# First layer's attention: queries and keys projected once and stacked by DMA

**Trace summary.** How to read it: one execution, slowest core, us unless ns; L and a number is a source line. 1 busy time by engine, 2 the same in 40 slices (tenths; PEclk the granted TensorE clock), 3 DMA queues, 4 the chain that set the end, 5 groups by cost and what they waited for, 6 DMA issues and landing times.

```text
span 2364.5 us, 48601 instructions
## 1 busy us (share of the span) xinstructions
PE 2033.5 (86%) x13758; PEld 1522.2 (64%) x13758; DVE 1946.7 (82%) x4846; ACT 1215.9 (51%) x1950; POOL 668.3 (28%) x1019
## 2 busy tenths in 40 slices
PE   6117999999999997787998988989989889899897
PEld 6104666666666664665777777767767777777776
DVE  5776888888888885346999998998999989999997
ACT  3003555655556555333554655555556555556564
POOL 3012454455544555004031121130311211202110
PEclk9999999999999999898999999999999999999999
DMA  6000111110111100560000000000000000000000
GB/s 242 0 0 25 29 29 30 29 29 27 29 29 30 29 27 19 145 162 10 1 14 8 6 10 7 6 15 2 12 9 5 11 7 6 15 2 12 8 1 10
DMA packets 74098, 64.18 MB, mean 27 GB/s; under 512 B 8208, under 2 KB 70544, under 8 KB 73648
## 3 DMA queue, kind: packets, MB, share of 16 engines
q1 hardware_dynamic: 69744, 53.35, 7.9%
q0 software_dynamic: 4160, 8.53, 1.1%
HBM read 24.49 MB, written 20.58 MB: 19 GB/s over the span
## 4 chain that ended last, share of the span: by engine, by line
PE 21%; DVE 21%; issue 9%; ACT 2%; DVEq 1%; POOL 0%; ACTq 0%; POOLq 0%
DVE s_acc L1570 5%; PE s_ps_d L1904 5%; DVE s_gh L1549 3%; DVE s_fmax L1585 3%; PE s_ps_c L134 3%; PE s_ps_c L136 2%; PE s_ps_c L1822 2%; PE s_ps_c L135 2%; DVE s_cur L1638 1%; PE s_ps_u L134 1%; DVE s_feat L1587 1%; PE s_ps_d L1913 1%; PE s_ps_u L136 1%; PE s_ps_u L135 1%; ACT s_feat L1708 1%
## 5 line engine op out<-in xcount | busy, mean ns | idle before, releaser
L767 DVE TENSOR_REDUCE a_mx<-a_ps_a 128x2 f32<-128x512 f32 x512 | 334.7, 684 | 74.3 <-PE a_ps_a L925 72.2
L1697 ACT ACTIVATE s_h<-s_ps_u,pack 128x512 f32<-128x512 f32 x256 | 176.0, 687 | 279.5 <-PE s_ps_u L136 279.5
L1904 PEld LDWEIGHTS s_ps_d<-s_down,s_h 128*128 128x128 f32 x2048 | 263.2, 191 | 83.4 <-DVE s_acc L1570 57.4
L1904 PE MATMUL s_ps_d<-s_down,s_h 128*128 128x128 f32 x2048 | 277.0, 278 | 38.9 <-DVE s_acc L1570 38.9
L861 ACT ACTIVATE a_ex<-a_ps_s 128x1024 f32<-128x1024 f32 x256 | 261.4, 1022 | 8.9 <-PE a_ps_s L946 8.5
L1702 ACT ACTIVATE s_th<-s_ps_g,s_half_b 128x512 f32<-128x512 f32 x256 | 174.7, 683 | 170.6 <-PE s_ps_g L136 170.1
L925 PE MATMUL a_ps_a<-a_kz,a_qs 128*128 128x512 f32 x512 | 222.5, 466 | 35.5 <-ACT a_full L855 16.7
L1570 DVE SCALAR_TENSOR_TENSOR s_acc<-s_ps_d,s_w,s_acc 128x128 f32<-128x128 f32 x768 | 215.0, 342 | 0.7 <-PE s_ps_d L1904 0.7
L946 PE MATMUL a_ps_s<-a_qm,a_kz 128*128 128x256 f32 x1024 | 209.4, 326 | 0.0
L1549 DVE SCALAR_TENSOR_TENSOR s_gh<-s_ps_g,s_gate_b,s_h 128x512 f32<-128x512 f32 x256 | 190.4, 744 | 11.9 <-issue 11.6
L646 POOL CAST a_upper<-a_full 128x256 fp32r<-128x256 f32 x256 | 114.9, 449 | 297.8 <-ACT a_full L855 213.6
(11 more groups left out here) (339 smaller groups left out, 4585.8 us busy)
## 6 DMA issues: line engine op xcount, KB each, us to landing
a_kz<-a_ks SPq DMA_DIRECT2D x256, 64.0 KB, 2.0
slots_in<-n_zero SPq DMA_DIRECT2D x8, 736.0 KB, 19.3
e_xs<-slots_in SPq DMA_DIRECT2D x23, 256.0 KB, 2.9
e_w<-pack_dram SPq DMA_DIRECT2D x46, 128.0 KB, 2.3
slots_out<-e_y SPq DMA_DIRECT2D x23, 256.0 KB, 2.5
x<-x_dram SPq DMA_DIRECT2D x8, 512.0 KB, 4.3
out_dram<-s_res SPq DMA_DIRECT2D x16, 256.0 KB, 2.3
pack<-pack_dram SPq DMA_DIRECT2D x1, 2656.0 KB, 13.8
```

The lines of the kernel that those rows point to most:

```text
L767: dve.tensor_reduce(mx[:, r.par, t, 4 * g + 2 * jp:4 * g + 2 * jp + 2], ps_a[place % 2][:, :].rearrange("p (h k) -> p h k", h=2), AX.X, AL ...
L1697: act.activation(h[:, x % 2], ps_u[:, :], ACT.Identity, bias=step(x)[1]).then_inc(h_ready, 1)
L1904: last = pe.matmul(ps_d[:, tiles(t)], h2[:, x % 2, tiles(t)], down[:, step(x)[4], :], start=(x == 0 and t == 0) or x >= NS, stop=x >= NS, ...
```

**Timings so far.**

| what | value |
|---|---|
| median of 3 runs | 2367.09 us (2365.11 to 2368.47) |
| profiled execution, its own time | 2366.44 us |
| span of the profile | 2364.5 us |
| granted TensorE clock, mean over the span | 0.987 |
| TensorE busy, 500 to 580 us | 76.52 of 80 us |
| VectorE busy, 500 to 580 us | 67.29 of 80 us |
| ScalarE busy, 500 to 580 us | 47.74 of 80 us |
| GpSimd busy, 500 to 580 us | 40.26 of 80 us |
| DMA engines' mean busy share, 500 to 580 us | 0.11 |

**Reference program.**

```python
x = x + _pos_encoding(S, d, yellow)[None, :, :]
Q, K, V = (proj(Wq, bq), proj(Wk, bk), proj(Wv, bv))      # (x @ W.T + b), split into heads
logits = jnp.einsum('bhqd,bhkd->bhqk', Q, K) / scale
logits = logits * scale_matrix
attn = jax.nn.softmax(logits, axis=-1)
out = jnp.einsum('bhqk,bhkd->bhqd', attn, V) * (1.0 + yellow * eps_adaptive)
...
out = out @ Wo.T + bo
x = x + out                                               # and a layer norm
```

**Change tried.** The weights of keys and of queries are gathered once, at the start of the attention, into two 128x128 blocks without copies. A batch element has two projections, P0 (keys) and P1 (queries). Each is biased, rounded to its upper half by GpSimd, and its lower half is made by VectorE; the pair of halves is written to a DRAM buffer `stack` and read back by six DMAs, three for the keys and three for the queries, each of which fills every fourth partition of `a_ks` or `a_qs`. The rows of a head are thus interleaved (upper, lower, upper, spare) instead of in blocks of eight. The copies from `a_ks` to `a_kz` stay. USES spreads the rows as two in each slot. The constant rows of ones and the zeros are set once, and the biases are loaded by 32 small DMAs during the first norm.

```diff
-USES = [["P0", "R4", "R5"], ["P1", "V0", "V1", "R6", "R7"], ["P2", "R8", "R9", "R10"], ["P3", "R11", "R12"],
-        ["P4", "R13", "R14"], ["P5", "R15"], ["P6", "N0", "N1"], ["P7", "N2", "N3"]]
+USES = [["P0", "R4", "R5"], ["P1", "V0", "V1", "R6", "R7"], ["R8", "R9"], ["R10", "R11"],
+        ["R12", "R13"], ["R14", "R15"], ["N0", "N1"], ["N2", "N3"]]
...
             def upper_half(p, s):
-                pool.wait_ge(full_ready, 8 * p.n + s + 1 + BASE)
-                pool.wait_ge(split, 8 * p.n + s - 1 + BASE)
+                pool.wait_ge(full_ready, 2 * p.n + s + 1 + BASE)
+                pool.wait_ge(stacked[s], 16 * p.n + BASE)
                 carry_wait(core, pool)
-                pool.tensor_copy(upper[:, s % 2], full[:, s % 2]).then_inc(upper_ready, 1)
+                pool.tensor_copy(halves[:, s, 0], full[:, s]).then_inc(upper_ready, 1)
...
         def _(sp):
-            sp.wait_ge(kz_zero, 1 + G + BASE)
+            sp.wait_ge(kz_zero, 5 + G + BASE)
...
+            def write(n, u):
+                sp.wait_ge(split, 2 * n + u + 1 + BASE)
+                carry_wait(core, sp)
+                sp.dma_start(stack[u], halves[:, u].rearrange("p a k -> p (a k)").bitcast(F32)).then_inc(stacked[u], 16)
+
+            def read(n, u, out, which, done):
+                sp.wait_ge(stacked[u], 16 * n + 16 + BASE)
+                carry_wait(core, sp)
+                rows = stack[u].rearrange("(q g) (a k) -> a q g k", g=G, a=2)
+                for r, a in enumerate(which):
+                    sp.dma_start(out[r:P:4, :, :].bitcast(F32), rows[a]).then_inc(done, 16)
+
             with sp.Fori(0, BATCH // 2) as i:
                 for par in range(2):
                     n = 2 * i + par
+                    write(n, 0)
+                    write(n, 1)
+                    for pair in range(2):
+                        sp.wait_ge(kz_in[pair], 64 * n + BASE)
+                    read(n, 0, ks, (0, 1, 0), ks_in)
+                    sp.wait_ge(qm_ready, 2 * n - 2 + BASE)
+                    read(n, 1, qs[:, par], (0, 0, 1), qs_in)
+                    sp.wait_ge(ks_in, 48 * n + 48 + BASE)
                     for pair in range(2):
                         two = slice(2 * pair, 2 * pair + 2)
-                        sp.wait_ge(split, 8 * n + 2 * pair + 2 + BASE)
-                        carry_wait(core, sp)
                         sp.wait_ge(scored, 8 * n - 12 + 4 * pair + BASE)
...
-            def halve(p, s):
...
+            def lower_half(p, s):
+
+                dve.wait_ge(upper_ready, 2 * p.n + s + 1 + BASE)
+                dve.tensor_tensor(halves[:, s, 1], full[:, s], halves[:, s, 0].bitcast(F32), ALU.subtract).then_inc(split, 1)
...
-                if u == 0 and r:
-                    halve(r, 7)
...
-                if u >= 1 and p:
-                    halve(p, u - 1)
+                if u in (1, 2) and p:
+                    lower_half(p, u - 1)
...
             def project(p, s, ps):
-                g, w = s % 4, field(core, "wk" if s < 4 else "wq")
                 pe.wait_ge(xpt_ready, p.n + 1 + BASE)
-                pe.matmul(ps[:, 0:SEQ], w[:, g * P:(g + 1) * P], xpt[:, p.par], start=True, stop=True).then_inc(projected, 1)
+                pe.matmul(ps[:, 0:SEQ], wkq[:, s], xpt[:, p.par], start=True, stop=True).then_inc(projected, 1)
...
                 if s % 4 == 0:
-                    pe.wait_ge(split, 8 * r.n + 5 + g + BASE)
+                    pe.wait_ge(qs_in, 48 * r.n + 48 + BASE)
                     pe.wait_ge(kz_in[g // 2], 64 * r.n + 64 + BASE)
```

More of the change, by code:

```diff
@@ L174, in norm_block @@
         ps_l = [ctx.enter_context(nc.psum_tensor(f"n_ps_l{u}", [P, 512], F32)) for u in range(2)]
-        w_first, w_in = sem("n_w_first"), sem("n_w_in")
+        w_first, w_in, b_in = sem("n_w_first"), sem("n_w_in"), sem("n_b_in")
         x_in = [sem("n_x_in_even"), sem("n_x_in_odd")]
@@ L202, in _ @@
             sp.dma_start(core.pack[:, FIRST:PACK], pack_dram[:, FIRST:PACK]).then_inc(w_in, 16)
+            for name, to in (("bq", core.bq), ("bk", core.bk)):
+                for j in range(4):
+                    for g in range(4):
+                        at = PACK + COLUMN_0[name][0] + g
+                        sp.dma_start(to[32 * j + g:32 * j + 32:4, :],
+                                     pack_dram[32 * j:32 * j + HD, at:at + 1],
+                                     allow_slow_non_contiguous=True).then_inc(b_in, 16)
             sp.wait_ge(zero_ready, 1 + BASE)
@@ L208, in _ @@
             sp.wait_ge(w_in, 32 + BASE)
+            sp.wait_ge(b_in, 16 * 32 + BASE)
             sp.wait_ge(filled, 16 * FILLS + BASE)
@@ L525, in uses, with attention_block @@
     return [(x[0], int(x[1:]), start + k) for k, x in enumerate(here[u])], [x for slot in here for x in slot]
-def attention_block(nc, core, slots_in):
+def attention_block(nc, core, slots_in, stack):
     with ExitStack() as ctx:
@@ L547, in attention_block @@
         small = sb("a_small", [P, 16])
-        bq = sb("a_bq", [P, 4])
-        bk = sb("a_bk", [P, 4])
+        bq = sb("a_bq", [P, 1])
+        wkq = sb("a_wkq", [P, 2, P])
+        one_rows = sb("a_one_rows", [2, G * SEQ])
         gamma = sb("a_gamma", [P, P])
@@ L553, in attention_block @@
         full = sb("a_full", [P, 2, SEQ])
-        upper = sb("a_upper", [P, 2, SEQ], F32R)
+        halves = sb("a_halves", [P, 2, 2, SEQ], F32R)
         qs = sb("a_qs", [P, 2, G, SEQ], F32R)
@@ L581, in attention_block @@
         split, kz_in = sem("a_split"), [sem(f"a_kz_in{u}") for u in range(2)]
-        kz_zero = sem("a_kz_zero")
+        kz_zero, ks_ones, turned_w = sem("a_kz_zero"), sem("a_ks_ones"), sem("a_turned_w")
+        stacked, ks_in, qs_in = [sem("a_stacked_k"), sem("a_stacked_q")], sem("a_ks_in"), sem("a_qs_in")
         reduced, dve_set, zeroed = sem("a_reduced"), sem("a_dve_set"), sem("a_zeroed")
@@ L622, in _ @@
             c.link(pool.tensor_tensor(factor, small[:, 5:6], small[:, 4:5], ALU.mult))
-            c.link(pool.tensor_scalar(bq[:, :], field(core, "bq"), factor, None, ALU.mult))
-            c.link(pool.tensor_scalar(bk[:, :], field(core, "bk"), field(core, "ones_k"), None, ALU.add))
+            c.link(pool.tensor_scalar(bq[:, :], core.bq[:, :], factor, None, ALU.mult))
             c.link(pool.tensor_scalar(eps, blue, 1e-6, 1e-5, ALU.mult, ALU.add))
@@ L635, in start @@
             def start(q):
-                pool.wait_ge(projected, 8 * q.n - 8 + BASE)
+                pool.wait_ge(projected, 2 * q.n - 2 + BASE)
                 pool.wait_ge(v_made, 2 * q.n - 2 + BASE)
@@ L685, in slot @@
             def slot(u, t, b, r, p):
-                if p:
+                if p and u < 2:
                     upper_half(p, u)
@@ L712, in _ @@
         def _(sp):
-            sp.wait_ge(kz_zero, 1 + G + BASE)
+            sp.wait_ge(kz_zero, 5 + G + BASE)
+            for j in range(4):
+                sp.dma_start(ks[32 * j + 3:32 * j + 8:4, :, :].bitcast(F32),
+                             one_rows[:, :].rearrange("p (g k) -> p g k", g=G)).then_inc(ks_ones, 16)
+            sp.wait_ge(ks_ones, 64 + BASE)
+            def write(n, u):
[8 more added lines that the diff above has]
+                    sp.dma_start(out[r:P:4, :, :].bitcast(F32), rows[a]).then_inc(done, 16)
             with sp.Fori(0, BATCH // 2) as i:
@@ L741, in _ @@
             c.link(dve.tensor_scalar(ang[:, :], ang[:, :], 3.1415925, -3.1415925, ALU.min, ALU.max))
+            dve.memset(one_rows[:, :], 1.0).then_inc(kz_zero, 1)
+            dve.memset(ks[:, :, :].bitcast(F32), 0.0).then_inc(kz_zero, 1)
+            for par in range(2):
+                dve.memset(qs[:, par].bitcast(F32), 0.0).then_inc(kz_zero, 1)
             dve.memset(kz[:, 0].bitcast(F32), 0.0).then_inc(kz_zero, 1)
@@ L776, in max_rows @@
                 dve.wait_ge(m_turned, 2 * r.n + BASE)
-                dve.tensor_copy(mrow[:, :, :, 24], mx_hi[:, :, :].bitcast(F32)).then_inc(mrow_ready, 1)
-                dve.scalar_tensor_tensor(mrow[:, :, :, 25], mx[:, r.par], -1.0, mx_hi[:, :, :].bitcast(F32),
+                dve.tensor_copy(mrow[:, :, :, 3], mx_hi[:, :, :].bitcast(F32)).then_inc(mrow_ready, 1)
+                dve.scalar_tensor_tensor(mrow[:, :, :, 7], mx[:, r.par], -1.0, mx_hi[:, :, :].bitcast(F32),
                                          ALU.mult, ALU.subtract).then_inc(mrow_ready, 1)
@@ L845, in _ @@
         def _(act):
+            for u, name in enumerate(("wk", "wq")):
+                for g in range(G):
+                    act.activation(wkq[:, u].rearrange("p (j d g) -> p j d g", d=HD, g=G)[:, :, :, g],
+                                   field(core, name)[:, g * P:(g + 1) * P].rearrange("p (j r d) -> p j r d", j=4, r=4)[:, :, 0, :],
+                                   ACT.Copy).then_inc(turned_w, 1)
             act.wait_ge(reduced, 9 + BASE)
             act.activation(pe_t[:, :], ang[:, :], ACT.Sin).then_inc(pe_ready, 1)
-            act.wait_ge(setup, 18 + BASE)
```

(14 more changed lines are left out.)

**Predicted.** TensorE was taken to bound each 22.73 us period; saving 2.2 to 2.8 us over about 31 periods gives 70 to 85 us, less about 6 us added at the start: 2295 us, range 2262 to 2345 us.

**Effect.** The edit cost 2.1% of the run time.

The changed kernel is slower: 2416.45 us median of 4 runs (2410.46 to 2420.58) against 2367.77 us of the kernel before, a ratio of 1.0206 with a 95% interval of 1.0182 to 1.0229, which is 49 us more. The profiled execution has a span of 2413.9 us; its mean granted clock of TensorE is 0.949 (0.930 to 0.949 over the four runs), where that of the kernel before was 0.987 (0.964 to 0.987 over its runs). A granted clock of 1.00 is TensorE's upper level, 2.4 GHz, and 0.50 its lower, 1.2 GHz.

A forecast was written before the change was run, and what follows sets the result against it.

The forecast's parts named there:

- So it should just stay off the path: Transfers before a batch element's first rows: about 9 us, begun 5 us after the first projection, rows needing them at perhaps 15.
- the chain's length: Halves to DRAM, back into stacked rows, then key copies: some 9 us in every period, with issue and semaphores.
- Each hop: One of three successive transfers before the first rows: 2.0 us, as the key copies took in the kernel before.
- The chain's start: The write of halves to DRAM in each period: begins about 5 us after the first projection.
- The gain: Six of eight projections leave each period: 1.5 to 2.1 us on TensorE plus most of 0.7 us waits, 2.2 to 2.8 us.
- the distance to the next instruction: On TensorE, a projection's delay of the scores behind it, taken as its cost: 0.25 us, or up to 0.35 us.
- The start: Added once at the start: three clears, 32 small bias loads and eight copies, about 6 us by estimate.
- strongest way to end slower: Each transfer takes 4 to 5 us, rows wait, period 24 us, time about 2410 us; chance of any slowing 0.12.
- The chance of 0.12 given to any slowing: Whole kernel: chance 0.12 of ending slower, against 0.84 for faster by over 0.2% and 0.04 for within 0.2%.

**Why the prediction was wrong.**

A gain of 72 us was forecast (2295 us) and a loss of 49 us was measured. The main cause is that the first rows of a batch element (the first matmuls of its queries with its keys, for the maxima of the logits) wait on TensorE for the chain of transfers (halves to DRAM, back into stacked rows, key copies), 119.0 us of idle time over the whole execution, and that behind this idle time TensorE runs at half its clock for some microseconds. With the same transfers, but those rows fed from constants, the kernel took 2256.86 us; with the wait kept and filled by matmuls whose output is thrown away, 2370.64 us; as changed, 2416.45 us. So of 160 us that stand between the kernel without the wait and the changed one, 114 us are the wait and 46 us the clock.

**The step that failed** is "So it should just stay off the path", on the chain of three transfers. The chain was reckoned to begin 5 us after the period's first projection and to take 9 us, and the rows to need it at 15 us, so with 1 us to spare. Measured in one period, it begins 501.15 - 494.92 = 6.23 us after the projection, takes 11.33 us, and is needed after 14.36 us (measured where the rows don't wait). It is 6.23 + 11.33 - 14.36 = 3.20 us late; the trace has 3.05 us of idle time there. All three terms erred towards lateness, by 1.2, 2.3 and 0.6 us, the chain's length most.

**Why the chain's length was mis-sized.** Each hop was priced at 2.0 us, one landing, with 3 us for issue and semaphores in all, for which no row was read. The landings were right in size: 2.2, 2.6 and 2.1 us. But a hop here isn't one transfer, and SyncE issues its DMAs one after the other: a read or a key copy holds it for about 0.6 us. In the third hop, 4.11 us, the rows wait for four key copies. In the second, 4.15 us, three reads of the keys and then three of the queries are issued before the first key copy; the last key read, issued about 505.5 us, lands 2.6 us later at about 508.1 us, and the last query read's issue ends at 506.29 + 1.80 = 508.09 us, so either would have held the copies. That the queue's time counts was shown by three more reads ahead of the key copies: they added 2.0 us to every period and 63 us to the kernel. The Trainium skill, "DMA: Bandwidth & Descriptors", section "Anatomy of one DMA — SWDGE (gpsimd) path", puts the fixed cost of a DMA issued through GpSimd at about 2.0 us and says that this cost "is dominated by completion latency, not setup latency". The landings of this trace, on SyncE's queue, agree in size with that.

**Waits that lie in the order of the program.** The first hop, 3.07 us, is longer than its landing because the write of the queries, issued at 503.44 us, stands ahead of the keys' first read: 0.87 us pass after the keys have landed. The chain's start is also late for such a reason. GpSimd had rounded the keys at 496.37 + 0.40 = 496.77 us, but VectorE made their lower half only at 500.62 us, behind maxima and other work that come first in its order, 3.85 us of the 6.23 us. Together these are 4.72 us, more than the 3.20 us by which the chain is late. No run moved them, so what another order would give back is open.

**The clock was left out altogether.** In the kernel before, between 260 and 900 us, TensorE idled for at most 0.54 us at a time, and its granted clock was 1.00. After the change it idled 3.05 us in a period and was granted 0.50 in the following 3.93 us of dense work, so four score matmuls took 1.20 us in place of 0.74 us. The Trainium skill, "TensorE: Matmul & The Clock Gate", section "What's actually happening", says that the low rate is the default state and that activity releases it; the trace agrees, since filling the same wait with matmuls held the clock at 1.00.

**The gain was right in its mechanism, and too small.** Removing six projections was put at 2.2 to 2.8 us a period. Measured without the wait it is 22.73 - 18.92 = 3.81 us. Of the kernel before, the timeline shows four of a period's eight slots, from the scores of one to those of the fourth behind it:

```profile
521.23 0.83 PE L946 MATMUL a_ps_s<-a_qm,a_kz 128*128 128x256 f32 x4
...
523.07 0.51 PE L925 MATMUL a_ps_a<-a_kz,a_qs 128*128 128x512 f32 x1 [0.43 <-DVE a_mx L767]
...
531.74 0.82 PE L946 MATMUL a_ps_s<-a_qm,a_kz 128*128 128x256 f32 x4
```

and of the kernel with constant rows the same four slots, with the same scores, weighted values and eight rows matmuls, but without four projections:

```profile
513.11 0.72 PE L989 MATMUL a_ps_s<-a_qm,a_kz 128*128 128x256 f32 x4
...
521.09 0.74 PE L989 MATMUL a_ps_s<-a_qm,a_kz 128*128 128x256 f32 x4
```

10.51 us against 7.98 us: 2.53 us for four projections, 0.63 us each, not the 0.25 to 0.35 us by which one pushes the next matmul, plus 0.12 us of waits. Six at that price are 3.8 us, the whole gain. By the starts in the two stretches, the projections themselves are 1.20 us of the 2.53 us, as reckoned; the eight rows went faster by 0.86 us, the scores by 0.32 us, other matmuls by 0.15 us. So the distance to the next instruction left out what a projection does to the matmuls behind it. One part of it is seen: rows and projections share two PSUM buffers, and a row waited 0.43 us for VectorE to empty one. That the sharing makes the rest is not shown.

**The sum.** From the first to the last period's first evacuation of keys by ScalarE lie 31 periods: 702.6 us in the kernel before, 586.4 us with constant rows, 688.1 us with the filled wait, 739.1 us as changed, or 22.67, 18.92, 22.20 and 23.84 us a period. So on average a period lost 3.75 us, gained 3.28 us by the wait and 1.64 us by the clock, net +1.18 us or 36.5 us over 31 periods. The start adds 186.4 - 178.0 = 8.4 us ahead of the first evacuation, forecast as 6 us. Together that is 44.9 us of the 45.3 us by which the attention ends later (the start of its last addition, on GpSimd, at 989.4 us in place of 944.1 us). The remaining 4 us of the span lie in the stages behind, and their cause is open.

The forecast's strongest way to end slower was named rightly: hops of 4 to 5 us, the rows wait on the chain, a period of 24 us, 2410 us. The hops came near that (3.07, 4.15 and 4.11 us). That its 24 us agrees with the measured 24.01 us is partly luck: it counted on a gain of 2.2 to 2.8 us and on no loss of clock, where the gain was 3.8 us and the clock took 1.64 us back. The chance of 0.12 given to any slowing was too small: a margin of 1 us stood against three terms of which the chain's start and its length rested on no row beyond the landing time.

**What to carry to other kernels.**

When work on an engine is replaced by a chain of transfers, price each hop as all its issues in a row plus the last landing, not as one landing, and set the start of the chain and the time of its first reader against each other in the shortened period, since the gain itself moves the reader forward. If the margin is smaller than one hop, move the reader (here the first four rows) further behind before counting on the gain. Look too at what stands ahead of each step of the chain in its engine's order. A wait that leaves TensorE idle costs more than its length: look at the granted clock behind it.

**What the runs showed of the hardware.**

- The issue of one DMA held SyncE for 0.33 us for a write of 256 KB to DRAM, for 0.6 us for a read of 128 KB or a key copy of 64 KB: the size in bytes does not order them. Why the smaller ones take longer was not tried.
- The 32 bias loads of 8 numbers each held SyncE for 10.88 + 10.63 = 21.5 us, about 0.67 us each. The eight fills behind them were issued from 42.82 us in place of 19.84 us, and SyncE's wait for their landing ended at 42.82 + 8.46 + 9.2 = 60.5 us in place of 19.84 + 6.66 + 20.9 = 47.4 us. The next stage's first ScalarE operation came at 64.5 us in place of 60.4 us; no run without these loads was made.
- Thirteen matmuls whose output is thrown away, put into a wait that stayed, made the kernel 46 us faster; the granted clock from 500 to 580 us was 1.00 in place of 0.89.
